# Two down tiles of the shared FFN moved behind the last expert, a scatter metered earlier, fewer turns on ones

### Which function is being tuned?

```python
x_lat = x @ fc1_w.T                                   # 512 -> 256
h = relu2(jnp.einsum('tl,eil->eti', x_lat, w1))       # 32 experts, 8 of them for each token
h = h * cw.T[:, :, None]
y_lat = jnp.einsum('eti,eli->tl', h, w2)
routed = y_lat @ fc2_w.T
shared = relu2(x @ shared_up_w.T) @ shared_down_w.T   # 512 -> 1024 -> 512
return (shared + routed).reshape(orig_shape)
```

### Which lines change?

HS of the first batch is also stored to DRAM. Two of this batch's four down tiles leave the stream; their weights and HS are loaded again behind the last round of the experts, into the space of the expert weights, and the 16 matmuls run there in place of the 12 products on ones. AWAY, the number of parts loaded ahead, goes from 6 to 5, as the held data lies behind those of the fifth, and the sixth waits for the held matmuls. The meter of the scatter ends ten steps ahead of the stream's end, where it was two. The turns around the first mean and variance go from 4 and 4 to 3 and 2.

```diff
+    hs_dram = nc.dram_tensor("hs_scratch", [KS, P, T], F32).ap()
...
+        HELD = K // 2
+        AWAY = 5
+        top[0] = kept + AWAY * TOPK * LAT
+        HELD_W = place(KS, HELD * P)
+        HELD_HS = place(KS, T)
...  (SyncE)
+            for n in range(KS // 2):
+                sp.wait_ge(S['up_ready'], n + 1)
+                sp.dma_start(hs_dram[2 * n:2 * n + 2].rearrange("k p t -> p k t"), HS[:, 2 * n:2 * n + 2]).then_inc(hs_stored[n], 16)
             sp.wait_ge(S['routed'], 2)
             ld(sp, FC2, 'fc2T').then_inc(S['fc2_loaded'], 16)
...
+            sp.wait_ge(S['w1_copied'], NP)
+            for n in range(KS // 2):
+                sp.wait_ge(hs_stored[n], 16)
+            sp.dma_start(HELD_W, down[:, :, HELD * P:]).then_inc(S['kept_loaded'], 16)
+            sp.dma_start(HELD_HS, hs_dram.rearrange("k p t -> p k t")).then_inc(S['kept_loaded'], 16)
+
             sp.wait_ge(S['m2_mm'], NP)
             for q in range(4):
                 sp.wait_ge(y_sent[q], 32 * (NP // 4))
-            AWAY = 6
             for g in range(AWAY):
                 load_parts(g)
             for g in range(NT):
+                if g == 0:
+                    sp.wait_ge(S['kept_mm'], HELD)
                 if g + AWAY < NT:
                     load_parts(g + AWAY)
...  (the meter)
-            done = order[:first + (len(order) - first - 2) * g // groups]
+            done = order[:first + (len(order) - first - 10) * g // groups]
...
+        HELD_BANK = (0, 5)
+        def tiles(b):
+            return K - HELD if b == 0 else K
+        def tiles_ahead(b):
+            return sum(tiles(a) for a in range(b))
...  (TensorE)
-                for m in range(K):
+                for m in range(tiles(b)):
...
+            pe.wait_ge(S['kept_loaded'], 32)
+            for m in range(HELD):
+                for k in range(KS):
+                    ins = pe.matmul(bank(HELD_BANK[m]), HELD_W[:, k, m * P:(m + 1) * P], HELD_HS[:, k],
+                                    start=(k == 0), stop=(k == KS - 1))
+                ins.then_inc(S['kept_mm'], 1)
             pe.wait_ge(S['fc2_loaded'], 16)
-            pe.wait_ge(y_sent[(NP - 1) % 4], 32 * (NP // 4))
-            for n in range(3 * TT):
-                pe.matmul(bank(0)[:, n % TT * P:(n % TT + 1) * P], ones, ones, start=True, stop=True)
...  (ScalarE, before HS is written again)
+                    if b == 1 and m % 2 == 0:
+                        act.wait_ge(hs_stored[m // 2], 16)
...  (VectorE)
+                if g == 0:
+                    dve.wait_ge(S['kept_evac'], HELD)          # in out(g)
...
+            def held(m):
+                dve.wait_ge(S['kept_mm'], m + 1)
+                n = K - HELD + m
+                dve.tensor_tensor(XN[:, 0, n], XN[:, 0, n], bank(HELD_BANK[m]), ALU.add).then_inc(S['kept_evac'], 1)
+
+            held(0)
             for g in range(NT):
                 combine(g)
+                if g == 0:
+                    held(1)
                 if g >= 2:
                     out(g - 2)
...  (TensorE, at the start)
             pe.wait_ge(S['den_ready'], K)
-            turn(STAT, 4)
+            turn(STAT, 3)
             mean(1, 0)
-            turn(bank(0), 4)
+            turn(bank(0), 2)
             var(1, 0)
```

More of the change, by code:

```diff
@@ L231, in build @@
             xT_copied m1_mm w1_copied h_relu h_ready m2_mm y_copied
-            halved combined yT_mm yT_ready fc2_loaded fc2_mm out_ready out_stored0
+            kept_loaded kept_mm kept_evac halved combined yT_mm yT_ready fc2_loaded fc2_mm out_ready out_stored0
             '''.split()}
@@ L236, in build @@
         y_sent = [sem(f"y_sent{q}") for q in range(4)]
+        hs_stored = [sem(f"hs_stored{n}") for n in range(KS // 2)]
         parts_loaded = [sem(f"parts_loaded{g}") for g in range(B * TT)]
@@ L300, in build @@
         assert top[0] <= end2
+        HELD = K // 2
[3 more added lines that the diff above has]
+        HELD_HS = place(KS, T)
+        assert top[0] <= kept + E * KL * INTER
+        top[0] = end2
         top[0] = end2
@@ L472, in part3_pool @@
                         elif downs:
-                            pool.wait_ge(S['down_mm'], K * (downs // KS))
+                            pool.wait_ge(S['down_mm'], tiles_ahead(downs // KS))
                     pool.indirect_dma_start(rows_in, bass.IndirectOffsetOnAxis(ap=POSU[:, n, j:j + 1], axis=0),
@@ L562, in down @@
                     pe.wait_ge(S['down_loaded'], 32)
-                for m in range(K):
+                for m in range(tiles(b)):
                     if k == 0 and b == 1 and m == 0:
                         pe.wait_ge(S['routed'], 1)
[L566 to L569, removed]
+                    for a in (b - 1, b - 2):
+                        used = DOWN_BANK[a][:tiles(a)] if a >= 0 else ()
+                        if k == 0 and DOWN_BANK[b][m] in used:
+                            pe.wait_ge(S['down_evac'], tiles_ahead(a) + used.index(DOWN_BANK[b][m]) + 1)
+                            break
                     ins = pe.matmul(bank(DOWN_BANK[b][m]), (DOWNW[:, k] if k < KS - 2 else DOWNT[:, k - KS + 2])[:, m * P:(m + 1) * P], HS[:, k],
@@ L634, in part2_pe @@
             pe.wait_ge(S['up_relu'], KS * B)
-            pe.wait_ge(S['down_evac'], K * B - 1)
+            pe.wait_ge(S['down_evac'], tiles_ahead(B) - 1)
             pe.wait_ge(S['w1_loaded'], 16 * 8)
@@ L638, in part2_pe @@
             m1(0, 0, 0)
-            pe.wait_ge(S['down_evac'], K * B)
+            pe.wait_ge(S['down_evac'], tiles_ahead(B))
             four(0, True)
@@ L698, in shared @@
                     elif b:
-                        act.wait_ge(S['down_mm'], K * b)
+                        act.wait_ge(S['down_mm'], tiles_ahead(b))
+                    if b == 1 and m % 2 == 0:
+                        act.wait_ge(hs_stored[m // 2], 16)
                     act.activation(HS[:, m], bank(n % 2), ACT.Relu).then_inc(S['up_relu'], 1)
@@ L729, in part2_act @@
             own_w1(0)
-            act.wait_ge(S['down_mm'], K * B)
+            act.wait_ge(S['down_mm'], tiles_ahead(B))
             own_w1(1)
@@ L881, in result @@
                 dve.tensor_tensor(YO[:, i % 4], bank(6 + i % 2).rearrange("p (c d) -> p c d", c=2), w, ALU.mult)                   .then_inc(S['y_copied'], 1)
-            dve.wait_ge(S['down_mm'], K * B)
+            dve.wait_ge(S['down_mm'], tiles_ahead(B))
             xT(0)
@@ L916, in down_tile @@
         def down_tile(dve, b, m):
-            n = K * b + m
-            dve.wait_ge(S['down_mm'], n + 1)
+            dve.wait_ge(S['down_mm'], tiles_ahead(b) + m + 1)
             dve.tensor_tensor(XN[:, b, m], XN[:, b, m], bank(DOWN_BANK[b][m]), ALU.add).then_inc(S['down_evac'], 1)
         def down(dve, b):
-            for m in range(K):
+            for m in range(tiles(b)):
                 down_tile(dve, b, m)
```

### Where does the old version spend its time?

One profiled execution on the slowest core, in us unless ns is written; L12 is line 12 of the kernel. 1 busy time (PEld: TensorE's weight loads), 2 busy tenths in 40 slices (PEclk: granted clock), 3 DMA queues, 4 the chain that ended last, 5 costly groups with the idle time before them and its releaser, 6 DMA issues.

```text
span 1127.2 us, 13113 instructions
## 1 busy us (share of the span) xinstructions
PE 1051.3 (93%) x4094; PEld 650.1 (58%) x4095; DVE 725.5 (64%) x1357; ACT 514.0 (46%) x784; POOL 470.7 (42%) x432
## 2 busy tenths in 40 slices
PE   0489999999999999999999989998999999999788
PEld 0344444444444444555544434446999999999787
DVE  8989759999999999852884000003555555555276
ACT  3466445666565655341221101113666666666211
POOL 3525014513451346300027667662666666666500
PEclk9989999999999999999999999998999999999889
DMA  4536025425551302122205647357776677766397
GB/s 141 180 125 188 0 38 165 160 64 127 173 162 52 94 19 81 45 37 75 75 26 190 227 155 243 125 193 196 158 157 156 156 156 157 156 157 159 129 400 284
DMA packets 186322, 157.23 MB, mean 139 GB/s; under 512 B 113824, under 2 KB 159392, under 8 KB 184224
## 3 DMA queue, kind: packets, MB, share of 16 engines
q1 hardware_dynamic: 170336, 113.12, 35.6%
q0 software_dynamic: 15936, 43.53, 12.3%
HBM read 67.09 MB, written 68.55 MB: 120 GB/s over the span
## 4 chain that ended last, share of the span: by engine, by line
PE 67%; DVE 16%; issue 6%; POOL 4%; DMA 3%; another core or an unknown queue 2%; ACT 0%; DVEq 0%; SPq 0%; POOLq 0%
PE banks L1650 24%; PE banks L605 12%; PE banks L616 12%; PE banks L543 7%; PE banks L570 4%; POOL slots_in L474 4%; PE banks L676 2%; PE banks L1665 2%; DMA arena<-parts 2%; PE banks L519 2%; DVE arena L1416 1%; DVE arena L1425 1%; DVE arena L1303 1%; DVE arena L1314 1%
## 5 line engine op out<-in xcount | busy, mean ns | idle before, releaser
L1650 PE MATMUL banks<-arena 128*128 128x512 f32 x896 | 391.0, 596 | 9.6 <-DVE arena L1370 5.1
L1650 PEld LDWEIGHTS banks<-arena 128*128 128x128 f32 x896 | 170.8, 191 | 226.8 <-issue 217.1
L482 POOL DMA_INDIRECT parts<-arena x160 | 170.9, 1068 | 124.6 <-DVE arena L881 99.1
L474 POOL DMA_INDIRECT slots_in<-arena x128 | 129.1, 1008 | 100.7 <-issue 91.6
L605 PEld LDWEIGHTS banks<-arena 128*128 128x128 f32 x1280 | 157.9, 195 | 7.9 <-issue 3.9
L605 PE MATMUL banks<-arena 128*128 128x128 f32 x1280 | 158.4, 278 | 3.1 <-DVE arena L857 3.1
L616 PE MATMUL banks<-arena 128*128 x640 | 151.1, 379 | 0.0
L881 DVE TENSOR_TENSOR arena<-banks,arena 128x512 f32<-128x512 f32 x80 | 55.3, 692 | 119.1 <-PE banks L616 83.7
L616 PEld LDWEIGHTS banks<-arena 128*128 128x128 f32 x640 | 115.6, 190 | 12.5
L543 PE MATMUL banks<-arena 128*128 128x512 f32 x256 | 117.2, 605 | 3.3 <-ACT arena L700 3.3
L570 PE MATMUL banks<-arena 128*128 128x512 f32 x256 | 114.1, 592 | 0.0
(11 more groups left out here) (182 smaller groups left out, 1237.0 us busy)
## 6 DMA issues: line engine op xcount, KB each, us to landing
slots_in<-arena SPq DMA_DIRECT2D x20, 1120.0 KB, 6.0
arena<-parts SPq DMA_DIRECT2D x16, 1024.0 KB, 10.0
arena<-fT SPq DMA_DIRECT2D x32, 256.0 KB, 2.9
arena<-w2T SPq DMA_DIRECT2D x4, 2048.0 KB
arena<-xT SPq DMA_DIRECT2D x4, 1024.0 KB, 8.5
arena<-xT POOLq DMA_DIRECT2D x4, 1024.0 KB, 9.8
arena<-w1T SPq DMA_DIRECT2D x2, 2048.0 KB
out<-arena SPq DMA_DIRECT2D x16, 256.0 KB, 6.8
```

Of the source, the lines that this page charges most:

```text
L474: pool.indirect_dma_start(rows_in, bass.IndirectOffsetOnAxis(ap=POSU[:, n, j:j + 1], axis=0), XLR[:, n].bitcast(mybir.dt.uint32), None).th ...
L482: pool.indirect_dma_start(parts, bass.IndirectOffsetOnAxis(ap=DESTU[:, g:g + 1], axis=0), YO[:, i % 4, c], None).then_inc(y_sent[i % 4], 16)
L1650: ins = pe.matmul(out, w[:, k, m * P:(m + 1) * P], x[:, k], start=(k == 0), stop=(k == kt - 1))
```

### How long did it take before?

| what | value |
|---|---|
| time, median of three | 1128.12 us |
| the profiled execution, its own time | 1128.99 us |
| its span | 1127.2 us |
| its mean granted TensorE clock | 0.985 |
| TensorE busy | 1051.3 us (93%) |
| VectorE, ScalarE, GpSimd busy | 64%, 46%, 42% |
| 128 scatters into slots_in, L474 | 583.2 to 767.0 us |
| up and down matmuls, L543 and L570 | 543.8 to 771.5 us |
| rounds of the experts, L605 and L616 | 775.2 to 1059.3 us |
| latent and fc2 products, L666 and L676 | 1072.9 us to the end |

### What did the forecast say?

Taken to bound the kernel: TensorE through the shared FFN, and the scatter that the experts await. 1128.1 - 10 (earlier experts) + 3 (end) - 1.5 (front) = 1119.6 us; predicted 1119.5, between 1112 and 1127.

### Faster or slower?

The edit cost 1.8% of the run time.

The changed kernel takes 1148.99 us, the median of 10 runs (1144.89 to 1154.9); the kernel before took 1128.15 us beside it (10 runs, 1125.16 to 1133.22). The ratio is 1.0185, with a 95% interval of 1.0157 to 1.0213: 1.9% slower.

What follows compares the result with a forecast made beforehand.

Steps and rivals of the forecast that it cites:

- the first and largest: Shared FFN and scatter: last scatter starts near 757, experts near 765; 10 us gained, about half of 21 us stalls lifted.
- 13.7 us earlier: Shared FFN stream: two tiles of eight down matmuls taken out, 16 x 0.86 = 13.7 us.
- The prediction's rival, at 1132 us: Scatter and end: scatter gains only 3 us, 7 us lost at the end, near 1132 us; slower overall given 0.07.
- Its first half: Scatter, in the rival: it keeps its stalls from busy transfers and gains only 3 us.
- TensorE busy without a break: Shared FFN before the change: TensorE taken as busy throughout, one of two things bounding the kernel.
- 3 us were charged: End of kernel: 3 us lost through the second tile's addition and one load of parts fewer in flight.
- about as early as forecast: Gap at the end: 3 MB loadable from about 1050, held tiles run about 1061 to 1075 and mostly fit.
- The second held tile's addition: End of kernel: it stands ahead of the second combine, part of the 3 us charged.
- The transfers of parts did run low: End of kernel: with one load fewer in flight, transfers may run dry for some 3 us near 1081.
- 1.5 us were forecast: Front: one of four turns of the 5.6 us block and two of the other block's go; 1.5 us gained.

### Why was the prediction wrong?

The main cause of the loss is the scatter's new meter. With it GpSimd issues its indirect DMAs (the scatter of rows into the expert slots) in a longer unbroken run at first, 56 instead of 32, and under such runs the signals of TensorE's finished matmuls reach the other engines up to 34 us behind their records. TensorE, which needs ScalarE's answer two steps later, then stood still for 28.2 us of the shared FFN, against 3.3 us before, and the matmuls behind each stop ran at a lower clock (granted 0.67 and 0.74 in the 20 us around the stops), so that those of the stream took another 6.6 us. Put on the old kernel alone, the new meter made it 1.1% slower (1139.9 against 1129.0 us; ratio 1.011, 1.007 to 1.0151). With the old meter and all else changed, the loss fell from 1.9% to 0.5% (1135.5 us, ratio 1.003 to 1.0073). With every scatter held back behind the stream, the matmuls ran without a gap in 208 us; with the scatters in the stream and the loads of the expert weights taken out of it, 39.0 us were idle. So the scatters do it, and the loads are not needed. That a long run of them is worse than broken ones is argued from the runs' lengths and not shown by an experiment of its own.

Point by point:

- The step that failed was the first and largest, that shortening the stream and lifting the meter would let the experts start 10 us earlier, near 765. They started at 788.3 instead of 775.2, 13.1 us later. The step took the scatter's pauses (21 us above 128 x 1.27 us) as half due to the meter, so that the last scatter would start near 757; it started at 762.9, 4.1 us earlier than before, and 2.1 us of that came with an earlier first one. The pauses are not the meter's to give: the first to the last scatter took 184 us before, 182 with the new meter, 183 with the new meter alone and 188 with the old meter on the changed kernel. The old meter's seven pauses, 14.0 us above the usual 0.30, do stand at its points, but by TensorE's records its conditions were met before each of them began. The longest stood from 668.6 to 673.05 us for an up step recorded as ended at 659.2 and a down step at 662.7: a late counter again. The pauses of 7 and 5 us that were left with the new meter are of the same kind. With the whole scatter behind the stream it took 164.9 us, close to the sum of its parts, and beside the stream without the loads of the expert weights 181.8 us; so stream and scatter slow each other.
- TensorE's matmuls in the stream were taken to end 13.7 us earlier once two tiles were gone. The matmuls did go, but no experts started earlier for it. With the old meter TensorE had to wait 12.3 us for the scatter, and the experts started at 777.3 us against 775.2 before; with the new one 28.2 us of waiting and the slower matmuls behind it more than filled the place, and they started at 788.3 us, against 787.8 where the meter alone was new.
- The prediction's rival, at 1132 us, was that the scatter keeps its stalls and gains only 3 us, and 7 us are lost at the end. Its first half came close (4.1 us gained at the last scatter), but the experts didn't follow the scatter. That the scatter could slow TensorE, a larger effect than any in the sum, was in no rival, although the trace of before had its sign: a ScalarE wait of 19.0 us that ended at 672.2 with no known releaser, and TensorE idle for 3.3 us right after it. The prediction calls TensorE busy without a break there.
- At the end 3 us were charged, and 5.2 us were lost. The 3 MB were issued at 1061.2 us, 9.5 us before the last round ended, about as early as forecast, but landed only at 1074, some 13 us later, so TensorE waited 3.9 us for them; after that pause the 16 held matmuls took 16.5 us, where 13.7 is their length at full clock (the granted clock from 1070 to 1080 us was 0.66, so part of it ran at 1.2 and not 2.4 GHz). The second held tile's addition stands ahead of VectorE's second combine, as the prediction said, and VectorE idled 4.3 us before it. From the end of the last round to the first fc2 product it took 24.0 us instead of 17.9. The transfers of parts did run low near 1090 to 1100 us, where the DMA share was 0.51.
- In front, 1.5 us were forecast for the fewer turns on ones, and about half of it came. The first matmul behind the turns starts at 67.74 instead of 68.33 us; over all kernels it is 67.5 to 67.8 us in the six with fewer turns and 68.3 and 68.5 in the two without. The first up matmul came 2.1 us earlier in the profiled execution, but it starts at 541.9 to 543.4 us in those six and at 542.8 and 544.0 in the two, so most of the 2.1 us is a difference between executions.

The Trainium skill states a fact that bears on this, in DMA: Bandwidth & Descriptors, section SWDGE vs HWDGE vs iDMA: the descriptors of DMAs issued by GpSimd are written by its own software into rings in SBUF, from which the DMA engines drain them, while DMAs issued by SyncE never touch this path. The runs agree with the parting of the two kinds in so far as only GpSimd's transfers held TensorE up (39.0 us idle against 0.0), at a DMA share of 0.3 against up to 0.65; whether these rings, the increments of the transfers, the recording of the trace or something else are in the way, no run here shows.

What stays open is that mechanism, and whether and why the lag grows with the length of an unbroken run. The changed kernel issued 56 scatters before the first pause, the kernel before 32, the new meter alone 40, the old meter on the changed kernel 48; TensorE's idle time in the stream was 28.2, 3.3, 16.8 and 9.5 us. The order is not strict, so the length of the first run is not the whole rule. In the rounds of the experts, where GpSimd issues 160 scatters in 282 us, in pairs with a pause of about 1 us, TensorE's two groups of matmuls waited only 1.9 and 0.0 us; this fits, but its scatters also write elsewhere. A meter with regular pauses of a few us was not tried.

### What carries over to other kernels?

Taking work off the busiest engine moves nothing where a second chain ends at the same point; measure that chain's own length first, here 181 to 188 us of scatters beside the stream whatever the meter was, and 164.9 us with no stream beside them. A throttle on an engine that isn't the busiest may protect another one: before it is loosened, look for waits without a known releaser that end well behind the records of the engine waited for, and price them. Work that is moved into a gap needs its inputs landed before the gap begins; here 3 MB issued 9.5 us before the gap came 3.9 us too late.

### What did the runs show of the hardware?

- A finished matmul's increment was seen up to 25 and 34 us after the matmul's record ends, while GpSimd issues indirect DMAs of 128 rows (0.97 us each, 0.30 us apart) without a pause. When no scatter ran, no such wait was longer than 6.27 us, what an up and a down step (6.87 us) leave beside ScalarE's 0.60 us.
- Beside the stream the 128 scatters took 181 to 188 us from the first start to the last, and 164.9 us without it.
- Under such runs of scatters TensorE slows down also within a step that holds no wait, to one record every 2.80 us instead of one every 0.43 us (the kernel with later bulk loads, 645 to 659 us), and in the changed kernel VectorE saw the four finished banks of one batch at intervals of 1.40, 2.80 and 4.20 us (its timeline below), where at 604.77 and 605.63 us in the same kernel it is 0.86 us.

```profile
686.20 0.69 DVE L963 TENSOR_TENSOR arena<-arena,banks 128x512 f32<-128x512 f32 x1 [79.88 <-PE banks L600]
687.60 0.69 DVE L963 TENSOR_TENSOR arena<-arena,banks 128x512 f32<-128x512 f32 x1 [0.71 <-PE banks L600]
690.40 0.69 DVE L963 TENSOR_TENSOR arena<-arena,banks 128x512 f32<-128x512 f32 x1 [2.12 <-remote]
694.60 0.69 DVE L963 TENSOR_TENSOR arena<-arena,banks 128x512 f32<-128x512 f32 x1 [3.51 <-remote]
```
